# Two conditioned linear-attention layers on one core: each engine's program written out unit by unit

### What does this kernel compute?

```python
def layer(x, emb, masked, H, ...):
    xn = layernorm(x) * g1 + b1
    q, k, v = xn @ Wq + bq, xn @ Wk + bk, xn @ Wv + bv
    k = where(masked, -inf, k)          # layer 1: adds (1 - mask) * -1e6
    v = where(masked, 0, v)             # layer 1: v * mask
    q = softmax(q, over the features of a head)
    k = softmax(k, over the positions)
    attn = einsum('bhse,bhsd->bhed', k, v)
    y = einsum('bhtd,bhed->bhte', q, attn)
    scale, shift = split(silu(emb) @ W_emb + b_emb)
    h = (layernorm(y) * g2 + b2) * (1 + scale) + shift
    return x + silu(h) @ W_out + b_out
```

### Which lines change?

- The loop over turns with `extra` is gone. Each engine's program is a written list of calls, in an order of its own; a unit's stages are no longer at fixed distances, and long functions are split (`x_rstd_of` from `x_norm`; `y_scale`, `y_sums_of`, `y_stat_of`).
- The transposed keys go to b_kv instead of b_k; `k_of` waits for `k_exp` of the unit before, not for its `ek_copy`.
- Setup is placed elsewhere: mask rows are cleared by ScalarE (four parts) instead of GpSimd, the bias row is loaded on ScalarE's DMA queue, the folding product of layer 0 uses the bank of b_y, `fold_product(1)` and the FiLM columns stand earlier, x of unit 2 is loaded before the mask rows.
- TensorE runs 13 products of constants (`turn`) before the first transposes of x.
- Waits are added that keep the buffers safe in the new orders. The arithmetic stays.

```diff
         @block.tensor
+            def turn(count):
+                pe.wait_ge(R["consts"], 1)
+                for _ in range(count):
+                    mm(by_seq(y_bank[1]), mask_pick[:, :], mask_pick[:, :].unsqueeze(1).broadcast_to([128, 4, 128]),
+                       start=True, stop=True)
...
             def k_of(u):
-                wait(pe, "ek", u)
+                wait(pe, "kexp", u)
...
             def k_transposes(u):
                 wait(pe, "ekn", u + 1)
-                wait(pe, "kexp", u + 1)
+                wait(pe, "at", u)
-                    last = nc.tensor.transpose(b_k[:, one(i)], ekn_t[u % 2][:, one(i)], ident[:, :])
+                    last = nc.tensor.transpose(b_kv[:, one(i)], ekn_t[u % 2][:, one(i)], ident[:, :])
...
-            for t in range(NU + 4):
-                n, a, b, c, e = t + 1, t, t - 1, t - 2, t - 4
-                if live(b):
-                    kv_of(b)
-                extra(t, 0)
...
+            turn(2); vector_transpose(); turn(5); fold_product(0); turn(6); x_transposes(0); q_rough(0); k_of(0)
+            x_transposes(1); q_max_transpose(0); v_of(0); cond_transposes(); q_of(0); x_transposes(2); q_rough(1)
+            k_of(1); v_of(1); q_max_transpose(1); k_transposes(0); film_products(); q_of(1); k_of(2); kv_of(0)
...
+            k_transposes(8); x_transposes(10); v_of(9); q_of(9); out_of(5); kv_of(8); q_rough(10); x_transposes(11)
+            y_transposes(6); k_of(10); k_transposes(9); y_of(8); v_of(10); q_max_transpose(10); kv_of(9); q_of(10)
...
+            q_max_transpose(15); v_of(15); y_of(14); k_transposes(15); q_of(15); kv_of(15); out_of(11); y_of(15)
+            y_transposes(13); out_of(12); y_transposes(14); out_of(13); y_transposes(15); out_of(14); out_of(15)

         @block.scalar
+            def zero_masks(l, half):
+                act.wait_ge(R["ones"], 1)
+                part = mask_rows[l][:, half * 2048:half * 2048 + 2048]
+                nc.scalar.activation(part.rearrange("r (m c) -> r m c", c=512),
+                                     ones[:, :].unsqueeze(1).broadcast_to([128, 4, 512]), ACT.Copy, scale=0.0
+                                     ).then_inc(RL["mask_zero"][l], 1)
...
             def ek_copy(u):
-                nc.scalar.copy(ek[u % 2][:, :], b_k[:, :]).then_inc(S["ek"], 1)
+                nc.scalar.copy(wide(ek[u % 2], u), wide(b_kv, u)).then_inc(S["ek"], 1)
```

More of the change, by code:

```diff
@@ L22 @@
 V_G1, V_B1, V_BS, V_BT, V_G2, V_B2 = range(4, NV)
+UNITS = [(l, f, G) for l in (0, 1) for f in range(0, NSEQ, G)]
+NU = len(UNITS)
+FIRST = [min(u for u in range(NU) if UNITS[u][0] == l) for l in (0, 1)]
 MASK_ROWS = (2, 3)
@@ L118, in cond_attention @@
         b_y = ctx.enter_context(nc.psum_tensor("b_y", [128, G, 256], F32))
-        x_in = [sem(f"x_in{g}") for g in range(SPL)]
+        x_in = [sem(f"x_in{g}") for g in range(FIRST[1])]
         w_in = [sem(f"w_in{l}") for l in (0, 1)]
@@ L157, in _, with rows, load_x, load_mask_rows @@
         def _(sp):
[L158 to L162, removed]
+            def rows(array, u):
+                _, f, n = UNITS[u]
+                return array[f:f + n].rearrange("b t d -> t b d")
+            def load_x(u):
+                sp.dma_start(slots(u), rows(x, u)).then_inc(x_in[u], 16)
+            def load_mask_rows(l, first):
+                sp.wait_ge(R["mask_parts"], l + 1)
+                sp.wait_ge(RL["mask_zero"][l], 2)
+                for r in range(MASK_ROWS[l]):
+                    sp.dma_start(mask_rows[l][r:r + 1, :], mparts[:, first + r, :]
+                                 ).then_inc(mrow_in[l], 16)
@@ L178, in _ @@
-            mask_rows_of(0, 0)
+            load_x(2)
+            load_mask_rows(0, 0)
             sp.dma_start(w_emb[:, :, :, :], emb_w).then_inc(emb_in, 16)
             sp.dma_start(w_raw[:, 1], weights[:, 1]).then_inc(w_in[1], 16)
[L181 to L188, removed]
@@ L189, in _ @@
-            sp.wait_ge(S["dout"], 16 * SPL)
+            for u in range(3, FIRST[1]):
+                load_x(u)
+            load_mask_rows(1, 2)
+            for u in range(FIRST[1], NU):
+                wait(sp, "res", u + 1)
+                sp.dma_start(rows(out, u), slots(u)).then_inc(S["dout"], 16)
+            sp.wait_ge(S["dout"], 16 * (NU - FIRST[1]))
         @block.gpsimd
@@ L335, in x_stat_of @@
                 wait(dve, "xadj", u - 1)
-                for i in range(G):
+                for i in range(UNITS[u][2]):
                     last = nc.vector.bn_aggr(x_stat[u % 2][:, i, :], x_sums[u % 2][:, i, :])
@@ L473, in _ @@
[L473 to L500 removed]
+            dve.wait_ge(R["consts"], 2)
@@ new lines, in fold_product @@
+            def fold_product(l):
+                ps = y_bank[0] if l == 0 else b_out
+                pe.wait_ge(brow_in, 16)
+                pe.wait_ge(R["ones"], 1)
+                if l == 1:
+                    for k in (0, 1):
+                        pe.wait_ge(RL["film"][k], 1)
+                    pe.wait_ge(R["valid_cols"], 1)
+                mm(ps[:, 384:512], ones[0:1, 0:128], bias_row[0:1, l, 384:512], start=True, stop=True)
+                mm(ps[:, 0:384], frac_row[0:1, :], bias_row[0:1, l, 0:384], start=True, stop=False)
@@ new lines, in film_products @@
+            def film_products():
+                pe.wait_ge(R["cond_cols"], 1)
+                pe.wait_ge(R["valid_cols"], 1)
+                pe.wait_ge(emb_in, 16)
+                for l in (0, 1):
+                    for part in (0, 1):
+                        o = 128 + l * 64 + part * 32
+                        for k in (0, 1):
+                            last = mm(b_out[:, o:o + 32], w_emb[:, l, k, part * 128:part * 128 + 128],
+                                      cond_t[:, k, :], start=(k == 0), stop=(k == 1))
+                last.then_inc(R["film_ps"], 1)
@@ L633, in x_transposes, with k_of @@
                 wait(pe, "xl", u)
-                for i in range(G):
+                if u == 0:
+                    pe.wait_ge(R["cols"], 1)
+                for i in range(UNITS[u][2]):
                     last = nc.tensor.transpose(b_xt[:, one(i)], xn[u % 2][:, i, :], ident[:, :])
                 last.then_inc(S["xt"], 1)
+            def k_of(u):
+                l, f, n = UNITS[u]
+                p = u % 2
+                wait(pe, "xh", u + 1)
+                wait(pe, "kexp", u)
+                if u == FIRST[l]:
+                    pe.wait_ge(mrow_in[l], 16 * MASK_ROWS[l])
+                    pe.wait_ge(RL["w_hi"][l], 1)
+                    pe.wait_ge(RL["w_lo"][l], 1)
+                ps = wide(b_k, u)
+                mm(ps, mask_pick[:, :], mask_rows[l][:, f * T:(f + n) * T], start=True, stop=False)
+                mm(ps, w_hi[:, l, K], wide(xh_t[p], u), start=False, stop=False)
+                mm(ps, w_lo[:, l, K], wide(xh_t[p], u), start=False, stop=False)
+                wait(pe, "xl", u + 1)
+                mm(ps, w_hi[:, l, K], wide(xl_t[p], u), start=False, stop=True).then_inc(S["k"], 1)
@@ new lines, in q_rough, with q_max_transpose @@
+            def q_rough(u):
+                l, _, n = UNITS[u]
+                wait(pe, "xh", u + 1)
+                wait(pe, "eq", u)
+                if u == FIRST[l]:
+                    pe.wait_ge(RL["w_hi"][l], 1)
+                for i in range(n):
+                    last = mm(b_q[:, one(i)], xh_t[u % 2][:, one(i)], w_hi[:, l, Q], start=True, stop=True)
+                last.then_inc(S["qm"], 1)
+            def q_max_transpose(u):
+                wait(pe, "qmax", u + 1)
+                nc.tensor.transpose(b_q[:, 0:64].bitcast(F16), q_nmax[u % 2][:, :], ident16[:, :]
+                                    ).then_inc(S["qmaxt"], 1)
@@ new lines, in q_of @@
+            def q_of(u):
+                l, _, n = UNITS[u]
+                p = u % 2
+                wait(pe, "xl", u + 1)
+                wait(pe, "qmaxT", u + 1)
+                if u == FIRST[l]:
+                    pe.wait_ge(R[f"shapes{l}"], 1)
+                ps = wide(b_q, u)
+                mm(ps, w_hi[:, l, Q], wide(xh_t[p], u), start=True, stop=False)
+                mm(ps, w_lo[:, l, Q], wide(xh_t[p], u), start=False, stop=False)
+                mm(ps, w_hi[:, l, Q], wide(xl_t[p], u), start=False, stop=False)
+                for i in range(n):
+                    last = mm(b_q[:, one(i)], spread[l][:, one(i)], q_nmax_t[p][:, :], start=False, stop=(i == n - 1))
+                last.then_inc(S["qc"], 1)
@@ new lines, in v_of @@
+            def v_of(u):
+                l, _, n = UNITS[u]
+                p = u % 2
+                wait(pe, "xl", u + 1)
+                wait(pe, "u", issued["zt"])
+                wait(pe, "vs", issued["v"])
+                if u == FIRST[l]:
+                    pe.wait_ge(RL["w_lo"][l], 1)
+                for i in range(n):
+                    mm(b_v[:, one(i)], xh_t[p][:, one(i)], w_hi[:, l, V], start=True, stop=False)
```

(63 more changed lines are left out.)

580 lines of the change are left out of this document (271 added, 309 removed).

### What did one profiled run look like?

One profiled execution on the slowest core, in us unless ns is written; L12 is line 12 of the kernel. 1 busy time (PEld: TensorE's weight loads), 2 busy tenths in 40 slices (PEclk: granted clock), 3 DMA queues, 4 the chain that ended last, 5 costly groups with the idle time before them and its releaser, 6 DMA issues.

```text
span 159.0 us, 3668 instructions
## 1 busy us (share of the span) xinstructions
PE 133.9 (84%) x1072; PEld 105.9 (67%) x1072; DVE 128.1 (81%) x447; ACT 105.6 (66%) x380; POOL 125.3 (79%) x248
## 2 busy tenths in 40 slices
PE   0767899939968999999999999999999999786661
PEld 0324579736656777787777778787868787665550
DVE  5588978868599989898989989898989887858431
ACT  3025435538577787878788888888888888872440
POOL 7676977998498899999999998989898983835600
PEclk9999999999999999999999999999999999999876
DMA  4272000180000000000000000000010202020323
GB/s 143 77 244 88 2 0 4 28 241 6 0 4 0 2 0 4 0 0 6 0 0 2 4 2 0 0 6 0 4 57 11 66 4 66 0 68 0 107 61 100
DMA packets 9317, 5.59 MB, mean 35 GB/s; under 512 B 604, under 2 KB 8912, under 8 KB 9298
## 3 DMA queue, kind: packets, MB, share of 16 engines
q1 hardware_dynamic: 9172, 5.32, 10.9%
q10 hardware_dynamic: 126, 0.04, 0.1%
HBM read 3.23 MB, written 2.10 MB: 33 GB/s over the span
## 4 chain that ended last, share of the span: by engine, by line
PE 38%; POOL 23%; DVE 22%; issue 8%; ACT 4%; DMA 2%; SPq 1%; POOLq 0%; DVEq 0%
POOL ekn_t L259 13%; PE b_kv L645 7%; PE b_k L705 6%; DVE h_t L371 4%; DVE q_nmax L364 4%; PE b_v L724 4%; ACT ek_t L554 4%; DVE k_nmax L358 3%; POOL yn L250 3%; DVE x_sums L329 3%; POOL xn L238 2%; PE b_q L716 2%; PE b_q L714 2%; PE b_q L712 2%; PE b_q L713 2%
## 5 line engine op out<-in xcount | busy, mean ns | idle before, releaser
L250 POOL TENSOR_SCALAR yn<-y_sb,y_adj,y_rstd 128x128 f32<-128x128 f32 x64 | 33.6, 541 | 1.7
L554 ACT ACTIVATE ek_t<-b_k,k_nmax 128x128 f32<-128x128 f32 x64 | 22.7, 366 | 14.1 <-DVE k_nmax L358 14.1
L238 POOL TENSOR_SCALAR xn<-xs,x_adj,x_rstd 128x128 f32<-128x128 f32 x64 | 27.7, 448 | 1.7
L259 POOL TENSOR_SCALAR ekn_t<-ek_t,k_rsum 128x128 f32<-128x128 f32 x64 | 22.6, 372 | 8.1 <-DVE k_rsum L378 8.1
L545 ACT ACTIVATE u_t<-b_v,film_b,film_a 128x128 f32<-128x128 f32 x64 | 24.2, 471 | 2.1 <-PE b_v L724 2.1
L245 POOL TENSOR_TENSOR y_rstd<-y_adj,neg_half 128x4 f32<-128x4 f32 x16 | 16.2, 1012 | 7.8 <-ACT y_adj L511 7.8
L673 PE MATMUL b_y<-attn,eq_t 128*128 128x144 f32 (+1 forms) x128 | 18.9, 291 | 0.8 <-DVE attn L351 0.8
L233 POOL TENSOR_TENSOR x_rstd<-x_adj,neg_half 128x4 f32<-128x4 f32 x16 | 16.3, 1022 | 3.4 <-ACT x_adj L511 3.4
L698 PEld LDWEIGHTS b_out<-w_raw,h_t 128*128 128x128 f32 x128 | 17.7, 201 | 0.6
L698 PE MATMUL b_out<-w_raw,h_t 128*128 128x128 f32 x128 | 17.7, 284 | 0.0
L673 PEld LDWEIGHTS b_y<-attn,eq_t 128*128 128x128 f32 x128 | 16.3, 190 | 1.2 <-DVE attn L351 1.0
(11 more groups left out here) (129 smaller groups left out, 357.9 us busy)
## 6 DMA issues: line engine op xcount, KB each, us to landing
xs<-in_x_dram SPq DMA_DIRECT2D x8, 256.0 KB, 3.9
out_dram<-xs SPq DMA_DIRECT2D x8, 256.0 KB, 2.3
w_raw<-in_weights_dram SPq DMA_DIRECT2D x2, 256.0 KB, 3.6
w_emb<-in_emb_w_dram SPq DMA_DIRECT2D x1, 512.0 KB, 3.9
mask_rows<-mparts SPq DMA_DIRECT2D x5, 8.0 KB, 1.8
cond_sb<-in_cond_dram SPq DMA_DIRECT2D x1, 32.0 KB, 3.2
vec_rows<-in_vectors_dram ACTq DMA_DIRECT2D x1, 10.0 KB
mask_i<-in_mask_dram ACTq DMA_DIRECT2D x1, 16.0 KB, 2.6
```

Source lines behind the costliest of these rows:

```text
L238: last = nc.gpsimd.tensor_scalar(xn[p][:, i, :], xs[:, u * G + i, :], x_adj[p][:, 0, i:i + 1], x_rstd[p][:, i:i + 1], ALU.add, ALU.mult)
L250: last = nc.gpsimd.tensor_scalar(yn[p][:, i, :], y_sb[p][:, one(i)], y_adj[p][:, 0, i:i + 1], y_rstd[p][:, i:i + 1], ALU.add, ALU.mult)
L259: last = nc.gpsimd.tensor_scalar(ekn_t[p][:, one(i)], ek_t[p][:, one(i)], k_rsum[p][:, i:i + 1], 1.0, ALU.mult, ALU.mult)
L554: last = nc.scalar.activation(ek_t[p][:, one(i)], b_k[:, one(i)], ACT.Exp, bias=k_nmax[p][:, i:i + 1], accum_out=k_sum[p][:, i:i + 1])
```

### What were the times without the change?

| | before |
|---|---|
| median of the timed runs | 160.57 us |
| the profiled execution's own time | 160.7 us |
| its span in the trace | 159.0 us |
| TensorE busy (1072 products) | 133.9 us, 84% |
| VectorE busy | 128.1 us, 81% |
| GpSimd busy | 125.3 us, 79% |
| ScalarE busy | 105.6 us, 66% |

### What happened to the run time?

Run time went down by 8.9%.

The kernel after takes 146.37 us (median of 5 runs, 145.65 to 146.59) against 160.57 us: ratio 0.9115, 95% interval 0.9095 to 0.9135. The profiled execution's span is 143.9 us against 159.0 us, 15.1 us less. Executions of one kernel differ in the granted clock of TensorE, and with it in time: those of the kernel before took 159.5 to 161.0 us at a mean clock of 0.98 and more, and some 163 us at 0.97.

The account below looks back on a forecast made before the run. The prediction took a loop through all engines to bound the settled kernel, only just, with TensorE's work close below. Settled units 2.3, early units 2.5, front 3.5 and end 1.0 sum to 9.3 us: 151.2 us, range 146.5 to 156.5.

Parts of the forecast that it names:

- The settled units: Nine units after unit 6: at most 0.38 us each to gain, 0.25 us expected, 2.3 us in all.
- the end: Last 16 us, TensorE busy 8.34 us: one unit's latency, of which running y work earlier takes 1 us.
- The forecast's loop: Settled stretch, k_of to next k_of: 7.77 us through all engines, with transposes back into b_k; the change cuts it.
- The front and the early units: Before the first unit 3.5 us; early units, at 8.52 us each between key products 1 and 6, 2.5 us.
- the folding products: Before the first unit, 3.67 us on the path; constant products ahead should halve that if TensorE changes speed.
- The way to the other side: Fixed order stalls on late inputs: 0.5 us lost in each of 16 units, only front kept, 165.1 us; slower 0.08.

### Why was the prediction right about the direction and too small?

The forecast was 151.2 us, 146.5 to 156.5; measured were 146.37 us, a gain of 14.2 us where 9.3 were summed up. Right were the direction and, in the main, the mechanism. Two steps failed. The settled units were held to be bound below by TensorE's busy time, 7.39 us a unit, so that they could give 0.38 us each at most, 2.3 us expected in all; they came down to 7.32 us by one measure and 7.19 by another and gave 4.0 to 5.8 us. And the end was given 1.0 us and gave 4.0. (In what follows, residual n is VectorE's addition of x for unit n, the last instruction of that unit; the written front is what begins before 31.4 us.)

**The main cause is the written order of the engines behind the first 31 us.** With the new bank, waits and setup all kept, the front's written order kept too, and only the calls behind 31.4 us put back into the old loop's order, the kernel took 160.22 us, as the kernel before (ratio 0.9989, 0.9952 to 1.0026). With the old order put back only behind 94.1 us it took 152.81 us. So the stretch from 31.4 to 94.1 us carries about 7.4 us and the rest about 6.4 us of the gain. These figures hold the price of changing over from one order to the other; the new setup with the old order from the start was not run. The transposed keys' new bank alone, in the old loop, gave 161.06 us: nothing. By the program it is needed for the order, since a key product that stands before the key transposes of the unit before must find b_k free; the written order without it was not run.

**How the order gains.** The forecast's loop was right in the main: in the old loop the key product of a unit stands on TensorE behind the transposes of the last unit's keys, and these wait for GpSimd's normalization (`ekn_t`). The waits of the kernel before, from 28 to 134 us, show it (us in total, times, longest):

```profile
PE b_k L705 <- POOL ekn_t L259: 5.9, 13, 2.5
```

From 28 to 120 us of the kernel after TensorE's products no longer wait for `ekn_t` (a weight load does, once, for 0.4 us); their only waits are

```profile
PE b_xt L713 <- POOL xn L242: 1.2, 2, 1.0
PE b_v L814 <- POOL yn L258: 0.6, 2, 0.4
```

What closed the loop was the order of the calls and not the bank. Nor is ScalarE's exponential on the settled chain of waits, as the forecast took it to be: there VectorE's own queue (`k_nmax`, `q_nmax`, `h_t`, `x_sums`, `k_rsum`) fills the time between the key product and GpSimd. The forecast also left out how little room GpSimd had in that loop: per unit it waits for `k_rsum` (one over the sum of the keys' exponentials, from VectorE) only about 0.3 us. Extra work that raised GpSimd's busy time by 3.9 us between residuals 0 and 10 made that stretch 0.9 us longer in the old loop; in the new order 4.0 us of it made it 3.9 us longer, and 3.9 us on TensorE 2.7 us. In the old loop the added instruction went into the waits for `k_rsum`: 2.9 us of them stand in that stretch of the trace without it and none with it. In the new order that room is gone already. Over the whole kernel, at a like granted clock, the added GpSimd work (6.9 us) cost the old loop about 1.6 to 2.6 us and the new order 4.6 us. The whole account of GpSimd, from its first `x_rstd` to its last `yn`, added up from the records of the traces:

| kernel | first to last, us | length | busy | idle |
|---|---|---|---|---|
| before | 5.37 to 149.59 | 144.2 | 122.2 | 22.0 |
| written front, then old loop | 7.06 to 148.17 | 141.1 | 118.5 | 22.6 |
| written to 94.1 us, then old loop | 7.13 to 140.62 | 133.5 | 119.2 | 14.3 |
| after | 6.89 to 135.25 | 128.4 | 117.1 | 11.3 |

Of the 15.1 us of span, 10.8 us are idle time of GpSimd that has gone, and 5.1 us are work that is done elsewhere or runs shorter: among it the 1.8 us of clearing masks that ScalarE now does, the shapes of layer 0, which stand ahead of the first `x_rstd` now, and shorter tiles of `yn` (541 to 474 ns, 4.3 us in all); against these its other tiles take some 3 us longer. (The 10.8 and 5.1 exceed the 15.1 by 0.8 us, since GpSimd starts 1.5 us later and ends 0.7 us nearer to the end.)

**The middle: too small, and its bound was wrong.** The forecast took 7.39 us a unit, TensorE's busy time, for incompressible, and of 0.38 us to be had expected two thirds over nine units, 2.3 us. Measured were 5.8 us in 11 units: from 7.71 to 7.19 us between residuals, below that bound. Over the forecast's own nine units, between key products 6 and 15, it was 7.77 and 7.32 us, 4.0 us; the new order runs that part ahead, so the two do not agree. Busy time is not a floor: a 512-column product is recorded with 0.38 us but follows its neighbour every 0.22 us, so that each gap that is closed takes some 0.16 us out of the busy time, by these two figures. In 48 settled us of before, at a granted clock of 1.00, TensorE's records leave 13 gaps and it is busy 7.39 us a unit; in 44 us of after, at the same clock, they leave 4, and it is busy 42.44 us, or 7.06 us a unit. (Over the whole kernel its busy time fell from 133.9 to 129.9 us although 13 products were added, but there the clock of the start and the end has a part in it.)

**The end: too small by 3 us.** The forecast called the last 16 us one unit's latency and gave them 1.0 us. From residual 11 on they shrank from 19.3 to 15.3 us. The mechanism was named, y work earlier, and its size was wrong. Before, the chain of waits runs through GpSimd's `y_rstd` and `yn` of the last units up to 149.6 us, and only then through the last outputs; after, nothing of GpSimd is on the chain behind residual 11 (128.6 us). The order of the written list lets the outputs and the residuals of the last four units close up: residuals 11 to 15 take 15.9 us before and 11.9 after. Part of it is TensorE's clock: before, the granted clock is 0.85 in this stretch, after 0.99. On the chain of waits of before stand (start us, us, what)

```profile
149.65 1.09 PE b_v L724 x4
...
151.17 1.72 PE b_out L698 x8
```

and on that of after

```profile
134.02 0.91 PE b_out L831 x8
```

and the transposes of y of the last unit take 0.66 us there. By these rows some 1.2 us of the 4.0 are the clock, an estimate. It fits that the kernel after without its constant products, with the same calls behind residual 11, took 16.3 us there at a granted clock of 0.81, 1.0 us more than the kernel after at 0.99. The two kernels with the old order at the end had 0.74 and 0.72 and took 21.4 us each. The forecast had a clock of 0.82 in its row and priced nothing by it.

**The start: the sum was near, its reasons partly wrong.** The front and the early units were given 6.0 us, and residual 0 came 5.3 us earlier. But the folding products (weights times the first layernorm's shift, ahead of unit 0), which products of constants run before them were to halve, took 3.6 us as before (4.88 to 8.5 us). TensorE's products are short only from 10.7 us on; with the constants taken out this came at about 17 us, and two executions took 146.5 us, as the kernel after, and two 148.2 us, so the constants are worth between nothing and 1.8 us. The Trainium skill, "TensorE: Matmul & The Clock Gate", section "What's actually happening", says that the level, 1.2 or 2.4 GHz, follows how busy the array has been. The traces agree: the same product shape takes 0.63 us and then 0.38 us, and it changes earlier when something is run ahead. Nor do the terms add, as the sum took for granted. The written front with the old loop behind it had residual 0 3.0 us earlier than before and took 160.22 us in all, no less than before: its middle was 0.5 us longer and its end 2.1 us, at a granted clock of 0.74 against 0.85.

**The way to the other side** was a fixed order that stalls an engine at an item whose input is late. It did not happen in the new order: between 31 and 117 us the trace puts two waits of GpSimd down to another engine, 0.2 us each. But not every order with the same idea gains. Behind the same front, a regular loop with the key product a turn ahead took 156.10 us: its cycle closed through ScalarE, whose copies of the values the product of keys and values waited for. That loop with a few neighbours swapped to mend it took 158.91 us, with GpSimd idle only 1.6 us in five units. So "one turn of slack for the keys" is not the whole cause either; the placing call by call matters, and which of its places matter most stays open.

### What carries over to other kernels?

When several engines are 75 to 85% busy and wait for each other in turns, look at the order of each in-order queue before the durations. Find the item on the busiest engine that stands behind a trip through all the others, and free the buffer that forces it there. Check such a plan through to the last unit: a faster front can be lost at the end, and a regular loop can close its cycle on another engine. Do not take an engine's busy time per unit as a floor when its records overlap; added work of a known size tells whether there is room.

### What did the runs show of the hardware?

`h_t`, a VectorE instruction with two SBUF inputs, holds GpSimd up where the two meet. In the kernel before, the last tile of `yn` began at 89.77 us and took 0.88 us instead of 0.45 us while `h_t` ran on VectorE:

```profile
89.61 0.72 DVE L371 SCALAR_TENSOR_TENSOR h_t<-tanh_t,u_t 128x512 f32<-128x512 f32 x1
```

```profile
88.48 2.17 POOL L250 TENSOR_SCALAR yn<-y_sb,y_adj,y_rstd 128x128 f32<-128x128 f32 x4
```

Without such a meeting the four tiles take 1.73 us. Added up over GpSimd's tiles, every clearly longer one of before and of after overlapped `h_t`: 13 of them and 5.9 us before, 8 and 4.4 us after, 14 and 6.3 us in the mended regular loop, which made nearly every unit pay it. "SBUF — State Buffer" of the Trainium skill, section "SBUF: two separate sides", has it as an exclusive lock, held for a whole instruction, between GpSimd and a VectorE operation with two SBUF inputs; the traces agree, with 0.43 to 0.52 us a meeting, and once 1.04 us. In a written order `silu` can be placed where GpSimd waits anyway; what that alone gives here was not run.
